# Dispatch in plain fp32 on 32-row tiles instead of block-diagonal fp32r products

### What is the reference?

```python
logits = einsum('bgtd,des->bgtes', grouped, controller) + tie
perm = (logits == max over t).astype(float)
dispatched = einsum('bgtd,bgtes->bgesd', grouped, perm)     # each of 128 experts takes one token of each group
inner = relu(einsum('bgesd,desf->bgesf', dispatched, f1) + bias)
intermediate = einsum('bgesf,esfd->bgesd', inner, f2)
out = einsum('bgesd,bgtes->bgtd', intermediate, perm)
```

### What was edited?

The dispatch is computed in fp32 straight from `xn2`. A group's 32 tokens are 32 partitions, so a product takes a 32-row tile of the array: 32 tokens x 128 channels as weights, 32 tokens x 128 experts moving. A job is one batch and one column half; its four row tiles have one bank each, with the four token tiles of the batch side by side in a bank. Two row tiles alternate on PE at a time; the last two jobs alternate all four, the last of all in banks 0 to 3. The selection is turned four token tiles at a time and copied once to `perm`; the split into high and low parts and the block-diagonal operand are gone. ACT copies three of the four banks of a job to `dispT` and DVE one; in the last two jobs each copies two. Groups are numbered row tile first, 16 c + t for row tile c and token tile t, in `dispT` and all that follows.

```diff
         dispT = place("dispT", 2, EXPERTS, NG)
         x_cur_from = at[0]
-        x_cur_high, x_cur_low = (place(f"x_cur_{n}", 4, C, dt=F32R) for n in ("high", "low"))
-        perm_bd = place("perm_bd", 2, 4, P, dt=F32R)
+        perm = place("perm", NT, EXPERTS)
...
-        END01, END2, END3, ENDW = L01 + 3, L2 + 5, L3 + 4, LW + 1
-        XN_TURNED = L01 + 4
-        def perm_job(t):
-            return PREP[t % 2] + L01 + 2 + t // 2 + (1 if t >= 4 else 0)
-        MIX0 = [PREP[0] + END01 + 8, PREP[1] + END01 + 8, END2, END3] + [ENDW + 8 + 2, ENDW + 8 + 2, ENDW + 8, ENDW + 8]
+        XN_TURNED, ENDW, FFN0 = L01 + 3, LW + 1, LW + 8
+        PERM_BANK = (0, 1, 3, 1)
+        PERM_JOB = (PREP[0] + L01 + 2, PREP[1] + L01 + 2, L3 + 4, PREP[1] + L01 + 4)
+        LAST_ROWS = (PREP[0] + L01 + 4, PREP[1] + L01 + 5, L2 + 5, L3 + 5)
+        def row_tile(i, c):
+            return (4 + c, ENDW + i) if i < 7 else (c, LAST_ROWS[c])
+        MIX0 = [n + 1 for n in LAST_ROWS] + [FFN0 + 2, FFN0 + 2, FFN0, FFN0]
         COMB0 = [n + jobs for n, jobs in zip(MIX0, (6, 6, 5, 5, 0, 0, 5, 5))]
...
             out_proj(0, L2, L3)
+            pe.wait_ge(perm_done, 1)
+            turn4(PERM_BANK[0], PERM_JOB[0], [permT[:, t * P:(t + 1) * P] for t in range(TILES)])
             values(3, 3, L01, LW)
...
-            def turn_perm(t):
-                if t % TILES == 0:
-                    pe.wait_ge(perm_done, t // TILES + 1)
-                turn4(t % 2, perm_job(t), [permT[:, t * P:(t + 1) * P]])
-            def dispatch(t):
-                pe.wait_ge(copied[t % 2], perm_job(t) + 1)
-                pe.wait_ge(cur_ready, t + 1)
-                for half in range(2):
-                    k = 4 + 2 * (t % 2) + half
-                    room(k, ENDW + t // 2)
-                    cols = slice(half * P, (half + 1) * P)
-                    nc.tensor.matmul(bank[k][:, :], x_cur_high[:, t % 4, cols], perm_bd[:, t % 2, :, :], start=True, stop=False)
-                    nc.tensor.matmul(bank[k][:, :], x_cur_low[:, t % 4, cols], perm_bd[:, t % 2, :, :],
-                                     start=False, stop=True).then_inc(filled[k], 1)
-            turn_perm(0)
+            def turn_perm(b):
+                pe.wait_ge(perm_done, b + 1)
+                turn4(PERM_BANK[b], PERM_JOB[b], [permT[:, t * P:(t + 1) * P] for t in range(4 * b, 4 * b + 4)])
+            def dispatch(i, tiles):
+                b, half = i // 2, i % 2
+                pe.wait_ge(xn2_kept, min(b + 1, BATCH - 1))
+                pe.wait_ge(copied[PERM_BANK[b]], PERM_JOB[b] + 1)
+                for c in tiles:
+                    room(*row_tile(i, c))
+                for t in range(TILES):
+                    for c in tiles:
+                        k, rows = row_tile(i, c)[0], slice(32 * c, 32 * c + 32)
+                        last = nc.tensor.matmul(bank[k][:, t * P:(t + 1) * P], xn2[rows, 4 * b + t, half * P:(half + 1) * P],
+                                                perm[rows, 4 * b + t, :], start=True, stop=True, tile_position=(32 * c, 0))
+                        if t == TILES - 1:
+                            last.then_inc(filled[k], 1)
+            turn_perm(1)
             turn_att(3, 3, L2)
             out_proj(2, L2, L3)
-            turn_perm(1)
+            dispatch(0, (0, 1))
             out_proj(3, L2, L3)
-            dispatch(0)
+            dispatch(0, (2, 3))
+            dispatch(1, (0, 1))
+            dispatch(1, (2, 3))
             turn_perm(2)
-            dispatch(1)
+            turn_xn(3, XN_TURNED, xn2_ready, xn2, NT - TILES)
+            dispatch(2, (0, 1))
+            dispatch(2, (2, 3))
+            route(3, XN_TURNED, L2 + 4)
+            dispatch(3, (0, 1))
+            dispatch(3, (2, 3))
             turn_perm(3)
-            dispatch(2)
-            turn_xn(3, XN_TURNED, xn2_ready, xn2, NT - TILES)
-            dispatch(3)
-            turn_perm(4)
-            route(3, XN_TURNED, L2 + 4)
-            for t in range(4, NT):
-                if t + 1 < NT:
-                    turn_perm(t + 1)
-                dispatch(t)
+            for i in (4, 5):
+                dispatch(i, (0, 1))
+                dispatch(i, (2, 3))
+            dispatch(6, range(4))
+            dispatch(7, range(4))
             for k in range(4, 8):
-                pe.wait_ge(copied[k], ENDW + 8)
+                pe.wait_ge(copied[k], FFN0)
+            for k in range(4):
+                pe.wait_ge(copied[k], MIX0[k])
             def expand(rnd):
                 s = rnd % 2
                 pe.wait_ge(f1_loaded[rnd], 32)
-                room(4 + s, ENDW + 8 + rnd // 2)
+                room(4 + s, FFN0 + rnd // 2)
...
-                    turn4(i, COMB0[i] + t // 2, [interT[:, half, :, 4 * t + c] for c in (2 * a, 2 * a + 1) for half in range(2)])
+                    turn4(i, COMB0[i] + t // 2, [interT[:, half, :, 16 * c + t] for c in (2 * a, 2 * a + 1) for half in range(2)])
...
+        def take_dispatched(eng, copy, i, tiles):
+            b, half = i // 2, i % 2
+            for c in tiles:
+                k, job = row_tile(i, c)
+                eng.wait_ge(filled[k], job + 1)
+                copy(dispT[:, half, :, 16 * c + 4 * b:16 * c + 4 * b + 4],
+                     bank[k].rearrange("p (t e) -> p e t", t=TILES)).then_inc(copied[k], 1)
...
-            def take_dispatched(s, job, groups):
-                for half in range(2):
-                    k = 4 + 2 * s + half
-                    act.wait_ge(filled[k], ENDW + job + 1)
-                    nc.scalar.copy(dispT[:, half, :, groups], bank[k].rearrange("p (c e) -> p e c", c=4)).then_inc(copied[k], 1)
-            for t in range(3):
-                take_dispatched(t % 2, t // 2, slice(4 * t, 4 * t + 4))
+            take_dispatched(act, nc.scalar.copy, 0, (0, 2, 3))
+            take_dispatched(act, nc.scalar.copy, 1, (0, 2, 3))
             take_xn(XN_TURNED)
-            take_dispatched(1, 1, slice(12, 16))
-            with act.Fori(2, NT // 2) as i2:
-                for s in range(2):
-                    take_dispatched(s, i2, bass.ds(8 * i2 + 4 * s, 4))
+            for i in (2, 3, 4, 5):
+                take_dispatched(act, nc.scalar.copy, i, (0, 2, 3))
+            for i in (6, 7):
+                take_dispatched(act, nc.scalar.copy, i, (0, 1))
...
+            def take_perm(b):
+                k = PERM_BANK[b]
+                dve.wait_ge(filled[k], PERM_JOB[b] + 1)
+                nc.vector.tensor_copy(flat(perm[:, 4 * b:4 * b + 4, :]), bank[k][:, :]).then_inc(copied[k], 1)
             odds(3, 1)
             turned(0, L2, L3)
             odds(3, 2)
             turned(1, L2, L3)
             residual(3, 0, L3)
+            take_perm(0)
             odds(3, 3)
             turned(2, L2, L3)
             residual(3, 1, L3)
+            take_perm(1)
             turned(3, L2, L3)
-            def dispatch_operands(t):
-                dve.wait_ge(x_high_done, t + 1)
-                nc.vector.tensor_tensor(x_cur_low[:, t % 4, :], xn2[:, t, :], x_cur_high[:, t % 4, :].bitcast(F32),
-                                        ALU.subtract).then_inc(cur_ready, 1)
-                dve.wait_ge(filled[t % 2], perm_job(t) + 1)
-                if t >= 2:
-                    dve.wait_ge(filled[5 + 2 * (t % 2)], ENDW + t // 2)
-                nc.vector.tensor_tensor(perm_bd[:, t % 2, :, :], bank[t % 2][:, 0:P].unsqueeze(1).broadcast_to([P, 4, P]),
-                                        quarter[:, :].unsqueeze(2).broadcast_to([P, 4, P]), ALU.mult).then_inc(copied[t % 2], 1)
-            dispatch_operands(0)
             residual(3, 2, L3)
-            dispatch_operands(1)
             residual(3, 3, L3)
             variance(3, stat2, stat2_done, mean_var2, aggr2_done, var_eps2, eps2_added)
-            dispatch_operands(2)
+            take_dispatched(dve, nc.vector.tensor_copy, 0, (1,))
             second_norm(3)
-            dispatch_operands(3)
+            take_dispatched(dve, nc.vector.tensor_copy, 1, (1,))
+            take_perm(2)
             take_xn(high_in(3))
-            for t in range(4, 7):
-                dispatch_operands(t)
+            take_dispatched(dve, nc.vector.tensor_copy, 2, (1,))
             route_ties(L2 + 4)
-            dispatch_operands(7)
             route_max(L2 + 4)
-            dispatch_operands(8)
             route_pick(3)
-            for t in range(9, NT):
-                dispatch_operands(t)
+            take_dispatched(dve, nc.vector.tensor_copy, 3, (1,))
+            take_perm(3)
+            for i in (4, 5):
+                take_dispatched(dve, nc.vector.tensor_copy, i, (1,))
+            for i in (6, 7):
+                take_dispatched(dve, nc.vector.tensor_copy, i, (2, 3))
             def even_experts(rnd):
...
-            def high_part(t):
-                if t >= 4:
-                    pool.wait_ge(filled[5 + 2 * (t % 2)], ENDW + (t - 4) // 2 + 1)
```

(66 more changed lines are left out.)

### What did one profiled run look like?

The page is one execution under the profiler, slowest core; times in us unless marked ns, Lnnn a source line. Parts: engine busy times, 40 slices in busy tenths (PEclk is TensorE's granted clock), DMA queues, the critical chain, the costliest instruction groups (busy, mean ns, idle before and its releaser), DMA issues.

```text
span 294.7 us, 7895 instructions
## 1 busy us (share of the span) xinstructions
PE 255.0 (87%) x3113; PEld 216.6 (73%) x3113; DVE 194.7 (66%) x415; ACT 123.9 (42%) x224; POOL 63.4 (22%) x80
## 2 busy tenths in 40 slices
PE   3896028999999999999999999949788889989995
PEld 3896026999878799878799878737556688977773
DVE  5645970458784778775778775775989556655553
ACT  3434012344534454534454434443257835542231
POOL 0002970022351112351112351152323100000000
PEclk9999555999999999999999999968999999999999
DMA  7930144569103295003470613650999700002222
GB/s 217 247 73 5 42 144 180 127 136 265 54 0 71 86 209 192 13 0 71 129 84 0 234 51 71 150 67 3 197 194 193 273 4 4 2 2 72 73 73 71
DMA packets 39623, 30.07 MB, mean 102 GB/s; under 512 B 25232, under 2 KB 35504, under 8 KB 39600
## 3 DMA queue, kind: packets, MB, share of 16 engines
q1 hardware_dynamic: 39600, 29.74, 41.5%
HBM read 23.34 MB, written 4.33 MB: 94 GB/s over the span
## 4 chain that ended last, share of the span: by engine, by line
PE 77%; DVE 13%; issue 4%; ACT 2%; POOL 1%; DMA 1%; SPq 0%; DVEq 0%; ACTq 0%
PE bank L363 29%; PE bank L353 21%; PE bank L439 6%; PE bank L607 5%; PE bank L421 5%; PE bank L452 3%; PE bank L637 3%; PE bank L588 3%; DVE xn L860 2%; DVE q_scale L979 2%; DVE xnT_low L835 1%; DVE perm_bd L1060 1%; PE bank L556 1%; PE bank L557 1%; DVE q_bias L982 1%
## 5 line engine op out<-in xcount | busy, mean ns | idle before, releaser
L1143 POOL TENSOR_TENSOR score<-score,row_max 128x512 f32<-128x512 f32 x16 | 16.8, 1049 | 78.3 <-DVE row_max L889 78.3
L835 DVE TENSOR_TENSOR xT_low<-bank,xT_high 128x512 fp32r<-128x512 f32 x32 | 20.7, 687 | 12.1 <-ACT xT_high L677 12.1
L353 PEld LDWEIGHTS bank<-ident,interT 128*128 128x128 f32 x128 | 19.9, 253 | 6.8 <-issue 5.8
L677 ACT CAST xT_high<-bank 128x512 fp32r<-128x512 f32 x32 | 17.7, 594 | 14.1 <-PE bank L353 14.0
L353 PE MATMUL bank<-ident,interT 128*128 128x128 f32 x128 | 22.7, 322 | 0.9 <-DVE interT L657 0.9
L353 PE MATMUL bank<-ident,xn 128*128 128x128 f32 x64 | 9.8, 299 | 15.0 <-DVE xn L860 14.7
L799 ACT COPY dispT<-bank 128x512 f32 (+1 forms) x32 | 16.9, 590 | 9.7 <-PE bank L557 9.7
L1102 DVE COPY mixed<-bank 128x512 f32<-128x512 f32 x16 | 11.1, 693 | 13.8 <-PE bank L353 13.8
L439 PE MATMUL bank<-v_bd,probT 128*32 128x128 f32 x512 | 18.7, 291 | 1.6 <-issue 1.6
L353 PEld LDWEIGHTS bank<-ident,xn 128*128 128x128 f32 x64 | 7.6, 151 | 17.0 <-DVE xn L860 15.8
L363 PE MATMUL bank<-w_tok_high,xT_high 128*128 128x256 f32 x128 | 19.1, 291 | 0.0
(11 more groups left out here) (110 smaller groups left out, 611.8 us busy)
## 6 DMA issues: line engine op xcount, KB each, us to landing
x_sb<-x SPq DMA_DIRECT2D x16, 512.0 KB, 4.6
f_sb<-L_ffn_f SPq DMA_DIRECT2D x8, 512.0 KB, 12.8
v_bd<-v_scratch SPq DMA_DIRECT2D x16, 240.0 KB, 4.1
k_bd<-kT SPq DMA_DIRECT2D x16, 128.0 KB, 2.4
v_scratch<-v_sb SPq DMA_DIRECT2D x4, 512.0 KB, 2.9
f_early<-L_ffn_f SPq DMA_DIRECT2D x4, 512.0 KB, 5.4
f_late<-L_ffn_f SPq DMA_DIRECT2D x4, 512.0 KB, 6.8
out<-y_sb SPq DMA_DIRECT2D x16, 128.0 KB, 1.7
```

The source lines that it names most:

```text
L353: last = nc.tensor.transpose(bank[i][0:m, n:n + k], s, ident[0:k, 0:k])
L677: nc.scalar.copy(dst, bank[i][:, :]).then_inc(high_done[i] if done is None else done, 1)
L835: nc.vector.tensor_tensor(dst, bank[i][:, :], high_part.bitcast(F32), ALU.subtract).then_inc(copied[i], 1)
L1143: nc.gpsimd.tensor_tensor(rows, rows, row_max[:, t, :].unsqueeze(2).broadcast_to([P, 16, KEYS]), ALU.subtract).then_inc(shifted, 1)
```

### What were the times without the change?

| what | value |
|---|---|
| time, median of 3 executions | 295.24 us (293.95 to 296.77) |
| the profiled execution's own time | 296.49 us |
| its span in the trace | 294.7 us |
| PE busy | 255.0 us (87%) |
| DVE busy | 194.7 us (66%) |
| ACT busy | 123.9 us (42%) |
| POOL busy | 63.4 us (22%) |
| share of the last chain: PE, DVE | 77%, 13% |
| granted TensorE clock from 205 us to the end, in the windows | 1.00 |

### What was expected?

DVE was taken to delay the dispatch up to about 226 us, PE alone behind that. Expert products starting about 3.5 us earlier, with nothing behind them changed, gave 291.6 us, range 288.5 to 295.0 us.

### Did it help?

Run time went up by 0.67%.

| | before | after |
|---|---|---|
| median of 18 executions | 295.51 us (293.95 to 297.58) | 297.70 us (295.65 to 299.48) |
| ratio | | 1.0067, 95% interval 1.0041 to 1.0093 |
| profiled execution, time / span | 296.49 / 294.7 us | 296.71 / 294.6 us |
| PE, DVE busy | 255.0, 194.7 us | 253.8, 187.5 us |
| mean granted TensorE clock | 0.954 | 0.942 |

What follows compares the result with a forecast made beforehand.

Steps and rivals of the forecast that it cites:

- expert products start about 3.5 us earlier: End of the dispatch: the summed effect of shorter operand work, slower middle jobs and overlapped last jobs, about 3.5 us.
- nothing behind them changes: From the expert products' start to the kernel's end: no change in time was claimed.
- (2 - 0.7 + 3 - 1.5 + 1.9): Dispatch, us: operand pairs gone, selection copy added, routing's operands gone, middle jobs slowed by ACT's banks, last jobs overlapping.
- up to the last variance, where 1.3 us were forecast: Chain ahead of the last variance: two operand pairs go, about 2 us, less 0.7 us for a selection copy.
- a forecast 3: Routing: DVE no longer makes operands in it, about 3 us saved.
- a gain of 0.4 was forecast: Routing's end to expert products: 1.9 us from overlapping the last jobs, less 1.5 us for slower middle jobs.
- 58 ns an instruction in pairs: Dispatch on PE: 256 instructions at the contraction's price for two alternating row tiles, 14.8 us against 14.9 now.
- the feared serial case: Dispatch on PE: 32-row tiles do not overlap in pairs, 15 us more, ending near 304 us; slower by over 1%: 0.12.

### Why was the prediction wrong?

The forecast was 291.6 us, faster by over 1%; measured were 297.70 against 295.51 us, 0.7% slower. The forecast's main sum was: expert products start about 3.5 us earlier, and "nothing behind them changes". The second half of that sentence is the step that failed: their first two rounds took 8.02 us instead of 5.08. The first half came true by half.

- **The start of the expert products.** Forecast 3.5 us earlier; measured from the last scaling of the attention rows, 26.79 us instead of 28.50, so 1.7 us earlier. The gains and losses that the forecast lists (2 - 0.7 + 3 - 1.5 + 1.9) add up to 4.7 us and not to 3.5. Measured stage by stage: up to the last variance, where 1.3 us were forecast, nothing was won (5.75 us instead of 5.79), since 16 matmul instructions of the new dispatch, 1.09 us, now stand in the chain ahead of the last output projection. From there to the end of the routing it was 10.87 us instead of 13.16, so 2.3 us won of a forecast 3. From there to the first expert product it was 10.17 us instead of 9.55: 0.6 us lost where a gain of 0.4 was forecast. There TensorE waited 2.02 us for the last copies instead of 1.08, and no term stood for that.
- **The price of the products.** Forecast 58 ns an instruction in pairs, 14.8 us. At full clock a job's 32 instructions took 1.72 us, 54 ns each; the last two jobs, four row tiles at a time, 64 in 2.07 us, 32 ns each. Row tiles overlap, in pairs and in fours; the feared serial case did not come.
- **What was not in the sum: TensorE's clock.** Behind a wait of 1.2 us for a bank that DVE empties only after the last variance, the granted clock fell to the lower of its two levels (1.2 GHz), and the products and transposes there took 4.78 us. In three variants with dead products in TensorE's waits the trace shows the clock up at that place, and 3.18 us. With all waits filled the expansion started 25.21 us after the last scaling instead of 26.79, so this drop cost 1.6 us, all of it in the stretch up to the end of the routing. One of the three had no dead product at that wait: the drop does not come in every execution.
- **What was not in the sum: the supply of instructions.** This is the main cause of the loss. The products behind the dispatch do not change, but the time of their first two rounds did: 8.02 us instead of 5.08, which turned 1.7 us won into 1.1 us lost. The new dispatch sends TensorE 512 instructions (256 for matmul, each with a weight load) where the old one sent 128. TensorE's instructions come in blocks of 16 KB; with one round of 128 matmul instructions written out four times more in the kernel before, a block ran in 1.99 us but the next started only 3.46 us after it. In the old kernel 216 of the expansion's 256 matmul instructions ran through at the start, in the new one 17; there TensorE stood for 1.20 us and went on 1.5 us after the next block had landed. With the dispatch's instructions cut from 512 to 128 and every wait, copy and column kept (the weights of three in four token tiles left out), the two rounds took 5.25 us, and the kernel 294.64 us, ratio 0.9957 instead of 1.0067.
- **How the number of instructions acts.** It moves the places at which a block ends, and with them what is at hand when the dense stretch begins. With all 512 instructions and one dead product ahead, one trace shows the first block in time and the two rounds in 5.63 us. Why the block came late in the changed kernel is not shown; data transfers were still under way then (ended by about 234 us), as they were not at the kernel before's borders behind 236 us. They may have delayed it; no run tests that.
- **Clock and supply at the expansion.** In the changed kernel's trace one sees an idle time of 1.20 us and then 239 instructions, most of them at half clock. It looks as if the clock took 2.8 us. With the clock held at 1.00 by dead products, the stretch from the start of the expansion to the contraction's end was 27.78 us with all waits filled and 28.67 us with the last two filled, against 27.71: at full clock the same time went into idle times, 1.05, 1.61 and 0.92 us in the first of these traces, at the borders of blocks. So the low clock mostly hid the shortage. What it costs there by itself is open: in the trace with one dead product, also at full clock, the stretch was 26.27 us.

What stays open: from the last scaling to the contraction's end the two traces differ by 1.1 us, while the ratio of the timings stands for 2.0. About 0.3 us lies outside the span (below); the rest is within what single executions vary by (295.65 to 299.48 us for the changed kernel), and no run divides it.

### What carries over to other kernels?

Count the instructions of an engine, not only its busy time: a change that replaces few wide products by many narrow ones at equal busy time can leave TensorE without instructions in what follows, if that is itself a dense stretch of short ones. Idle time "issue" at equal counts of instructions, 128 pairs here, is the sign of it, and a hardware loop or wider products are the cures to try (here 9.2 us less for the loop, 1.1% less for the wider products). When a low clock seems to explain a loss, hold the clock and see whether the time goes: here it mostly uncovered the limit behind it.

### What was not expected of the hardware?

- Dense short products were limited by the supply of instructions: a round of 128 matmul instructions of 64 columns with their weight loads took 1.99 us to run, but the next started 3.46 us after it; as a loop four rounds took 7.87 us without a pause.
- Whether the granted clock fell behind the same wait of 1.2 us differed between executions. With dead products on 32 rows in the waits it fell (0.72 in the stretches behind), with dead products of about the same busy time on 128 rows it stood at 1.00; this is one trace each, and a hint only.
- The time outside the span grew: the changed kernel's executions took 2.0 to 2.1 us more than their span, the kernel before's 1.8, and the one with a quarter of the dispatch's instructions 1.9 to 2.0. The cause is open.
